# Key and value GEMMs by Strassen's scheme with seven half-size products in place of eight

**Profile.** The page is one execution under the profiler, slowest core; times in us unless marked ns, Lnnn a source line. Parts: engine busy times, 40 slices in busy tenths (PEclk is TensorE's granted clock), DMA queues, the critical chain, the costliest instruction groups (busy, mean ns, idle before and its releaser), DMA issues. The chain is left out here.

```text
span 1992.5 us, 46921 instructions
## 1 busy us (share of the span) xinstructions
PE 1912.3 (96%) x18846; PEld 1514.7 (76%) x18846; DVE 1053.3 (53%) x1813; ACT 706.5 (35%) x1145; POOL 443.8 (22%) x373
## 2 busy tenths in 40 slices
PE   8999999999998999999999899999799999999998
PEld 8988888888876777777776478888467777777787
DVE  6542322121125555555554566564678888884546
ACT  3221320111013444344344223333456676674211
POOL 0000000000002111111110333334456666651000
PEclk9999999999997999999999999999799999999999
DMA  6423544435277445445452445554754444532444
GB/s 227 147 107 127 169 148 156 148 104 198 86 278 283 165 192 220 170 193 217 166 199 76 165 169 190 189 189 162 219 168 138 145 144 147 152 112 105 144 144 141
DMA packets 171678, 328.74 MB, mean 165 GB/s; under 512 B 58320, under 2 KB 92752, under 8 KB 163344
## 3 DMA queue, kind: packets, MB, share of 16 engines
q1 hardware_dynamic: 169440, 326.05, 46.3%
q10 hardware_dynamic: 2096, 0.61, 0.1%
HBM read 200.25 MB, written 125.83 MB: 164 GB/s over the span
## 5 line engine op out<-in xcount | busy, mean ns | idle before, releaser
L1486 ACT ACTIVATE a_pt<-a_st_bank 128x1024 f32<-128x1024 f32 x128 | 131.2, 1025 | 267.3 <-PE a_st_bank L1535 267.3
L1831 POOL TENSOR_TENSOR a_sm<-a_sm,a_nmax 113x1024 f32<-113x1024 f32 x84 | 159.7, 1908 | 86.0 <-DVE a_nmax L1882 86.0
L1428 DVE TENSOR_REDUCE a_nmax<-a_s_bank 128x8 f32<-128x1024 f32 x122 | 149.2, 1223 | 12.8 <-PE a_s_bank L1523 6.3
L1398 POOL TENSOR_TENSOR wo_xin<-wo_xin,wo_gbias 128x1024 f32<-128x1024 f32 x16 | 38.1, 2382 | 362.1 <-DMA wo_xin<-in_x 362.1
L1876 DVE TENSOR_TENSOR a_sm<-a_s_bank,a_band 113x1024 f32<-113x1024 f32 x84 | 102.6, 1222 | 23.6 <-PE a_s_bank L2127 20.6
L227 PE MATMUL q_qb<-q_xt_hi,wq_hi 128*128 128x512 f32 (+1 forms) x320 | 111.6, 349 | 0.8 <-DVE wq_lo L169 0.8
L227 PE MATMUL q_qb<-q_xt_hi,wq_lo 128*128 128x512 f32 (+1 forms) x320 | 111.0, 347 | 0.0
L227 PE MATMUL q_qb<-q_xt_lo,wq_hi 128*128 128x512 f32 (+1 forms) x320 | 110.9, 347 | 0.0
L2127 PE MATMUL a_s_bank<-a_ks,a_qs 64*49 64x256 f32 x1344 | 96.2, 402 | 14.8 <-DVE a_sm L1876 8.8
L1228 PE MATMUL f_banks<-f_hi,f_xt_hi 128*128 128x512 f32 x256 | 105.7, 413 | 3.7 <-DVE f_x L1124 2.3
L1882 DVE TENSOR_REDUCE a_nmax<-a_sm 113x16 f32<-113x1024 f32 x84 | 102.5, 1220 | 2.9
(11 more groups left out here) (248 smaller groups left out, 4449.0 us busy)
## 6 DMA issues: line engine op xcount, KB each, us to landing
k<-raw SPq DMA_DIRECT2D x64, 256.0 KB, 2.5
a_qs<-q SPq DMA_DIRECT2D x16, 1024.0 KB, 5.5
a_ks<-k SPq DMA_DIRECT2D x16, 1024.0 KB, 7.4
a_vraw<-v SPq DMA_DIRECT2D x32, 304.0 KB
q_xin<-in_x SPq DMA_DIRECT2D x16, 512.0 KB, 4.5
q<-q_out_lo SPq DMA_DIRECT2D x32, 256.0 KB, 2.6
q<-q_out_hi SPq DMA_DIRECT2D x32, 256.0 KB, 2.7
kv_cin<-in_ctxT SPq DMA_DIRECT2D x16, 512.0 KB, 5.0
```

The source lines that it names most:

```text
L1398: pool.tensor_tensor(xin[:, k, :], xin[:, k, :], gbias[:], ALU.add).then_inc(based, 1)
L1428: dve.tensor_reduce(to, scores[:].rearrange("p b (h x) -> p b h x", h=4), X, ALU.max, negate=True).then_inc(maxed, 1)
L1486: act.activation(pt[:, s % 2], st_bank[:].rearrange("p b (h x) -> p (b h) x", h=4), ACT.Exp).then_inc(expd, 1)
L1831: pool.tensor_tensor(sm[live, k], sm[live, k], nmax[live, k, :].unsqueeze(2).to_broadcast([LIVE, 16, KEYS]), ALU.add).then_inc(shifted, 1)
```

**Old kernel.**

| what | value |
|---|---|
| time, median of 3 runs | 1990.04 us (1987.39 to 1990.24) |
| the profiled execution's own time | 1994.3 us |
| its span | 1992.5 us |
| granted TensorE clock, mean | 0.986 |
| PE (TensorE matmul) busy | 1912.3 us, 96% |
| PEld (TensorE weight load) busy | 1514.7 us, 76% |
| DVE (VectorE) busy | 1053.3 us, 53% |
| ACT (ScalarE) busy | 706.5 us, 35% |
| POOL (GpSimd) busy | 443.8 us, 22% |

**Task.**

```python
def _L0_xattn_ref(q, k, v, Wq, bq, Wk, bk, Wv, bv, interference, amp, Wo, bo):
    def proj(x, W, bias):
        y = x @ W.T + bias
        y = y.reshape(b, s, H, dk, M)
        return jnp.transpose(y, (0, 2, 1, 3, 4))
    qh, kh, vh = proj(q, Wq, bq), proj(k, Wk, bk), proj(v, Wv, bv)
    def interfere(x):
        return x + 0.1 * amp[0] * jnp.einsum('bhsdi,hij->bhsdj', x, interference)
    qh, kh, vh = (interfere(qh), interfere(kh), interfere(vh))
    ...
# k = v = ctx_4096: 2048 tokens x 1024; Wk and Wv: 1024 x 1024
```

**Change tried.** project_kv is replaced. The eight phases are four of keys and four of values, 512 tokens each. Each phase is a GEMM of 1024 x 1024 by 1024 x 512, cut into 2 x 2 blocks and done as seven products of half-size blocks in the Winograd form of Strassen's scheme, each still in three passes. The products of the keys use matmuls of 256 columns, those of the values 512. Products accumulate in PSUM on top of a running sum that ScalarE (keys) or VectorE (values) copies from bank to bank. Four sums of context blocks (T1 to T4) per phase and four sums of weight blocks (S1 to S4) per weight are new; T1 and T4 of most phases, S1, some of S4, and the low parts of C22 and C12 of the key phases are on GpSimd. The context is loaded again for the values, in rows of 1 KB instead of 512 bytes. DRAM's key tensor has another order of axes, two more weight rows are loaded during project_q, and attention0 takes its buffers at other addresses. One last value tile that attention0 stored before is now stored within the stage.

```diff
 def project_kv(nc, e):
+    PHASES, WEIGHTS = 8, 2
+    RING, HI_RING, COLS = 10, 3, 2 * P
+        bank_of = {0: zb, 1: zb, 2: wb, 3: zb, 4: xb, 5: wb, 6: xb}
...
         @block.gpsimd
         def _(pool):
-            for u in range(2):
-                pool.wait_ge(chi, u + 1)
-                pool.tensor_tensor(ct[1][:, slot(u)], source(u), ct[0][:, slot(u)].bitcast(F32),
-                                   ALU.subtract).then_inc(early_lo, 1)
...
+            def combine(n, which):
+                o = {k: source(7 * n + k) for k in range(7)}
+                if which == "T1":
+                    pool.wait_ge(combined["T3"], n + 1)
+                    pool.wait_ge(block_in[0], 16 * (n + 1))
+                    pool.tensor_tensor(o[3][:], o[3][:], o[0][:], ALU.subtract).then_inc(combined["T1"], 1)
+                else:
+                    pool.wait_ge(combined["T2"], n + 1)
+                    pool.wait_ge(block_in[1], 16 * (n + 1))
+                    pool.wait_ge(mm, product_done(7 * n + 6 - RING))
+                    pool.tensor_tensor(o[6][:], o[1][:], o[2][:], ALU.subtract).then_inc(combined["T4"], 1)
+            def result_lo(n, quad):
+                hi, lo = buffers(n, quad)
+                pool.wait_ge({"C22": c22_hi, "C12": c12_hi}[quad], n + 1)
+                pool.tensor_tensor(keys[lo][:].bitcast(F32R), keys[lo][:], keys[hi][:],
+                                   ALU.subtract).then_inc({"C22": c22_lo, "C12": c12_lo}[quad], 1)
...
+            for n in range(PHASES):
+                for i in range(7):
+                    if i == 0 and 0 < n < 4:
+                        result_lo(n - 1, "C12")
+                    if i == 4 and n != 3 and n + 1 < PHASES:
+                        combine(n + 1, "T1")
+                    if i == 5 and n != 3 and n + 1 < PHASES:
+                        combine(n + 1, "T4")
+                    if i == 6 and n < 3:
+                        result_lo(n, "C22")
+                    if n == 3:
+                        if i == 4:
+                            first_weight_sum(n // 4 + 1, 0)
...
         @block.vector
         def _(dve):
...
+            weight_lo(0, 0, 0)
+            operand_lo(0)
+            weight_lo(0, 0, 1)
...
+            weight_lo(0, 1, 0)
+            weight_lo(0, 1, 1)
+            operand_lo(1)
+            LOWS = {0: (), 1: (2,), 2: (3, 4), 3: (5,)}
+            for n in range(PHASES):
+                w, v = n // 4, n % 4
+                for i in range(7):
+                    T = 7 * n + i
+                    if T:
+                        take(*divmod(T - 1, 7), 1)
+                    if T == 0:
+                        for which in ("T3", "T2", "T4"):
+                            combine(0, which)
+                        third_weight(0, 0)
+                        second_weight(0, 0)
+                        fourth_weight(0)
+                    if T == 1:
+                        weight_lo(0, 2, 0)
+                        third_weight(0, 1)
+                        second_weight(0, 1)
+                        fourth_weight(1)
+                    if i == 4 and n + 1 < PHASES:
+                        combine(n + 1, "T3")
+                        combine(n + 1, "T2")
...
+                    for m in LOWS.get(T, (T + 2,)):
+                        if m < 7 * PHASES:
+                            operand_lo(m)
+                    if T == 1:
+                        weight_lo(0, 2, 1)
+                    if 2 <= T < 6:
+                        for h in range(2):
+                            weight_lo(0, T + 1, h)
...
+                    take(n, i, 0)
...
         @block.tensor
         def _(pe):
-            def keys(g, o):
-                n = NC * g + o
-                if n >= 4:
-                    pe.wait_ge(klo, n - 3)
-                three_passes(pe, by_tile(kb[:, o % 4, :]),
-                             lambda x, c: (wk.hi, wk.lo)[x][:, c, o * P:(o + 1) * P],
-                             lambda y, c: ct[y][:, base(g):base(g) + 4, c, :], range(NC)).then_inc(mm, 1)
...
+            def mark_written(pair, m):
+                pe.wait_ge(lo_done, m + 1)
+                for h in range(2):
+                    pe.matmul(pair[:, h, :], whi[0][:, 0, 0:P], chi[m][:, 0:2, :].rearrange("p c t -> p (c t)"),
+                              start=True, stop=True, skip_group_check=True)
+
+            def product(n, i, h):
+                m = 7 * n + i
+                pair = bank_of[i]
+                if h == 0:
+                    pe.wait_ge(lo_done, m + 1)
+                if n % 4 == 0:
+                    pe.wait_ge(w_lo, split_done(weight(n), i, h if keyed(n) else 1))
+                if i == 0 and n:
+                    pe.wait_ge(p5_out, 2 * n - 1 + h)
+                if i == 1:
+                    pe.wait_ge(copied_a, 2 * n + h + 1)
+                if i == 3:
+                    pe.wait_ge(c11_lo, 2 * n + h + 1)
+                if i == 4:
+                    pe.wait_ge(copied_b, 2 * n + h + 1)
+                if i == 6:
+                    pe.wait_ge(c22, 2 * n + h + 1)
+                opens = i in (0, 3)
+                if keyed(n):
+                    for q in (2 * h, 2 * h + 1):
+                        to = pair[:, h, (q % 2) * COLS:(q % 2 + 1) * COLS]
+                        for c in range(4):
+                            for x, y in ((0, 0), (0, 1), (1, 0)):
+                                a = pe.matmul(to, (whi, wlo)[x][i][:, c, q * P:(q + 1) * P],
+                                              (chi[m % HI_RING], low(m))[y][:, c, :], start=opens and q % 2 == c == x == y == 0,
+                                              stop=c == 3 and x == 1, skip_group_check=True)
+                else:
+                    for c in range(4):
+                        for y, x in ((0, 0), (0, 1), (1, 0)):
+                            a = pe.matmul(pair[:, h, :], (chi[m % HI_RING], low(m))[y][:, c, h * P:(h + 1) * P],
+                                          (whi, wlo)[x][i][:, c, :], start=opens and c == x == y == 0,
+                                          stop=c == 3 and y == 1, skip_group_check=True)
+                a.then_inc(mm, 1)
...
+            for r in range(4):
+                fill(("w", 0, r))
+            for n in range(PHASES):
+                for i in range(7):
...
+                    product(n, i, 0)
+                    for f in FILLS.get((T, 1), ()):
+                        fill(f)
+                    if n == PHASES - 1 and 1 <= i < 5:
+                        first_score(i - 1)
+                    if n == PHASES - 1 and i == 5:
+                        pe.wait_ge(maxed, 4)
+                        pe.transpose(fb[0:4 * UH, 0, 0:P], nmax[:], e.ident[:]).then_inc(turned, 1)
+                    product(n, i, 1)
...
-    e.k0 = dram("k0", [B, 32, 4, 32 * P])
+    e.k0 = dram("k0", [B, 4, 32, 32 * P])
```

More of the change, by code:

```diff
@@ L51 @@
 START = 32
-TOP = 229248
 def done(t):
@@ L296, in project_q @@
         mm = sem("q_mm"); qhi = sem("q_qhi"); qlo = sem("q_qlo")
-        e.wk_loaded = [later(e, nc, f"wk_loaded{r}") for r in range(RAW)]
+        e.wk_loaded = [later(e, nc, f"wk_loaded{r}") for r in range(6)]
         q_out = e.q_out = [later(e, nc, f"q_q_out{s}") for s in range(2)]
@@ L584, in project_kv @@
-        e.q_first, e.k_first = [q0, q1], [k0, k1]
[L585 to L597, removed]
@@ L604, in project_kv @@
-        row_in = sem("kv_row_in")
-        block = ctx.enter_context(nc.Block())
[L606 to L619, removed]
+        wsrc = [at(f"pj_wsrc{i}", LO_AT + 8192 * i, [P, 4, 512]) for i in range(7)]
@@ new lines, in project_kv @@
+        clo = [at(f"pj_clo{k}", src_at[k], [P, 4, COLS], F32R) for k in range(RING)]
+        chi = [at(f"pj_chi{k}", 55424 + 4096 * k, [P, 4, COLS], F32R) for k in range(HI_RING)]
+        a21, a22 = at("pj_a21", 22656, [P, 4, 512]), at("pj_a22", 30848, [P, 4, 512])
+        raw = at("pj_raw", 67712, [P, 2, D])
+        fold, bvf, bkf = e.fold, e.bvf, e.bkf
+        place_of = {"A": 14208, "B": 43136, "D": 51328, "X0": 39040, "X1": 6016, "X2": 10112}
+        keys = {k: at(f"pj_out_{k}", v, [P, 2, 4, P]) for k, v in place_of.items()}
@@ new lines, in project_kv @@
+        e.wo_hi = at("wo_hi", HI_AT, [P, NC, D], F32R)
+        banks = ps("pj_banks", [P, 8, 512])
+        zb, wb, xb, fb = banks[:, 0:2, :], banks[:, 2:4, :], banks[:, 4:6, :], banks[:, 6:8, :]
+        bank_of = {0: zb, 1: zb, 2: wb, 3: zb, 4: xb, 5: wb, 6: xb}
+        differences = sem("su_differences")
+        late_in = [sem(f"pj_late_in{r}") for r in range(2)]; raw_in = [sem(f"pj_raw_in{k}") for k in range(2)]
+        block_in = e.block_in
+        filled = sem("pj_filled"); emptied = sem("pj_emptied")
@@ new lines, in project_kv @@
+        c22_lo = sem("pj_c22_lo"); c12_lo = sem("pj_c12_lo"); c21_hi = sem("pj_c21_hi"); c21_lo = sem("pj_c21_lo")
+        stored = {k: (later(e, nc, f"pj_stored_{k}") if k in ("A", "X1", "X2") else sem(f"pj_stored_{k}")) for k in total}
```

(113 more changed lines are left out.)

680 lines of the change are left out of this document (455 added, 225 removed).

**Effect.** New time over old: 1.0062, so slower.

The changed kernel took 2000.94 us (median of 6 runs, 1996.73 to 2004.63), the kernel before 1988.75 us (6 runs, 1986.93 to 1990.24). The ratio is 1.0062, with a 95% interval of 1.0047 to 1.0077: slower by about 12 us. The forecast was 1970 us. All times in this part and the next that are read from a trace are of one execution; the profiled spans differ by 9.6 us (2002.1 and 1992.5), the medians by 12.2.

The account below looks back on a forecast made before the run. The prediction took TensorE to bound the kernel where the change acts. From 1990 us it took off 31 for matmuls and added 7 for first-phase waits and 6 for smaller costs, about 1971; it predicted 1970 us, range 1959 to 1985.

Parts of the forecast that it names:

- main term: Key and value GEMMs on TensorE: one product in eight removed, 31 us less on the path that sets the end.
- two terms for what goes against it: Key and value stage: TensorE waits 7 us in the first phase, and three smaller things cost about 6 us more.
- three smaller things: Writes that mark banks, weight change at the fifth phase, later row of maxima at the stage's end: about 6 us.
- The matmul sum: Key and value GEMMs: 341 us before; after, values 149 us and keys 161 us, so 31 us less.
- The first step that failed: First phase: about 37 us of dependent VectorE work makes TensorE wait 7 us, ahead of products 2 and 3.
- The second: Operand sums and low parts, off the critical path: GpSimd takes 2.37 us per 1024 elements, some 8 us per steady phase.
- The third: Bank-marking writes, the weight change at the fifth phase and the later row of maxima cost about 6 us.
- The rival: All 56 products: late sums make each wait 0.6 us, halving the clock in long stretches; about 2000 us, chance of slower 0.08.

Follow-up runs that it names:

- the fastest kernel tried: Changed kernel with three groups of transfers reordered, product 2's low part earlier, GpSimd's three first-phase sums on VectorE: 1977.32 us, ratio 0.9916 to the kernel before.

**Why the prediction was wrong.**

The forecast was 1970 us, faster by 19; it was 2001 us, slower by 12. (Its sum, 1990 - 31 + 7 + 6, is 1972 and not 1971, which changes nothing.) Its main term held. Its two terms for what goes against it, 7 us of waits in the first phase and 6 us for three smaller things, were 13 us together where the stage lost 39 us to waits and lower clock, and some 4 more at its end. The largest single cause that the runs isolate is the order of transfers on SyncE's one queue: another order, alone, gave 11.7 us back, 10 of them in phases 1, 3 and 4 (phases and products are counted from 0). The second is that VectorE and GpSimd hold each other up.

**The matmul sum held.** The forecast said that 256-column matmuls come every 120 ns and 512-column ones every 222, and that 31 us go. Measured, an undisturbed key product takes 5.76 us (48 x 120 ns) and a value product 5.44 (24 x 227 ns), 314 us for all 56. Before it was 1536 matmuls at 443 in 100 us, 347 us. 33 us went.

**The first step that failed: that the first phase has some 37 us of VectorE work and makes TensorE wait 7 us.** The phase lost 16 us. VectorE was busy 55.4 of its 63.6 us: 32 operations of 1024 elements a partition took 51.7 us where 1.22 us each would be 39, and taking results out of the banks came to 6 more. Six of the 32 took 3.3 to 3.5 us, each beside an operation of GpSimd, 12.8 us above their price. TensorE stood 7.0 us ahead of product 2, whose operand's low part was behind three sums for a later half, and from 255 to 265 us the clock was 0.55. With this one low part put ahead of the sums, products 1 and 2 took 19.1 us together in place of 21.8, but the phase was as long (60.8 us) as in a run that left it alone (60.5). So the wait that the forecast looked for is there, but VectorE's total is what the runs point to: it was busy 55 us in the phases of 59 to 64 us, and 50 and 52 us in the two of 57.

**The second: that GpSimd's operations cost 2.37 us each and lie off the path.** That price came from a kernel in which VectorE did not want SBUF at the same time. Here GpSimd's sum took 3.4 us, and the VectorE operation of two SBUF inputs that stood beside it 3.3 in place of 1.22: both end as if they had taken turns. An operation with one input in PSUM kept its 0.68 us; two of them, shown as one row of 1.27 us, lie within a GpSimd operation from 381.38 to 384.60 us:

```profile
382.27 1.27 DVE L996 TENSOR_TENSOR pj_out_X<-pj_banks,pj_out_X 128x512 f32<-128x512 f32 x2
```

Offloading one sum thus cost VectorE 2.1 us to spare it 1.2. With GpSimd's three sums of the first phase put on VectorE, all of them took 1.22 us and VectorE's busy time in the phase fell from 55.0 to 50.4 us. The Trainium skill, GPSIMD Engine Reference, section Key points, says that GpSimd shares its SBUF interfaces with VectorE and contends with VectorE instructions that have two SBUF inputs; the trace agrees, 3.3 against 1.22 us. With the four steady operations of each phase moved to VectorE instead, the first phase became 6.4 us shorter, and the stage as a whole did not (386.8 us from its first product to attention, 385.8 without the move), since phases 1 and 3 then waited longer for loads: 14.0 us for a context block in place of 8.8, and 12.0 for a weight row in place of 8.3.

**The third, and the largest: the 6 us for the bank marks, the weight change and the later row of maxima, with no term for the transfer queue.** The weight change alone cost 6.6 us and the end of the stage 4. And every context block, weight row and result goes through SyncE's queue in program order. Ten key stores fill 10.6 to 13.0 us of it at the start of phases 1 to 4, and a store that waits for its low part holds all behind it: in the key phases the queue stood 21.1, 20.8 and 8.8 us for GpSimd's low parts of C22. These rows are SyncE's waits in the changed kernel from 225 to 420 us:

```profile
SPq L765 <- POOL pj_out_X L866: 21.1, 1, 21.1
SPq L765 <- POOL pj_out_B L866: 20.8, 1, 20.8
...
SPq L765 <- POOL pj_out_A L866: 8.8, 1, 8.8
```

GpSimd's speed is not behind these: with the same low parts on VectorE the queue stood 22.0, 21.1 and 8.7 us. SyncE reaches the store long before its low part is due. No run moved these stores, so what their standing costs is not shown.

So a weight row that TensorE needed in phase 3 was issued at 402.8 us, 15 us into the phase. TensorE waited 8.3 us for it, and at 405 to 415 us the clock was 0.66: 10 of the 14 us that phase 3 lost. Moving this one row ahead of the stores only handed the wait to the next row (5.3 us; ratio to the kernel before 1.0039). Moving both rows, two early rows and one store of each phase, without a change to any byte or any engine's work, shortened the way from the first product to attention from 384.1 to 372.5 us and took the kernel from 1.0031 to 0.9937 of the time before: faster than the kernel that the change replaced.

**The weight change stays.** Its 6.6 us were there in every run: the last key product takes 9.1 us to the start of the first value product, and that one 8.7. No experiment aimed at them. The trace shows what TensorE waits for in the first of the two, 3.2 us up to 450.27 us, VectorE's rows there:

```profile
445.63 3.40 DVE L970 TENSOR_TENSOR pj_out_D<-pj_out_D,pj_out_X 128x1024 fp32r<-128x1024 f32 x1
448.96 3.48 DVE L940 TENSOR_TENSOR pj_wlo<-pj_wsrc,pj_whi 128x1024 fp32r<-128x1024 f32 x3
```

The first of the three low parts in the second row, which ends at 450.2 us, is the one that the first value product needs. Ahead of it stands the low part of a key result, which only a store needs, at 3.40 us beside a GpSimd sum (444.58 to 447.94 us). The other order was not tried.

**The rival.** The way to a slower kernel was named as late sums in all 56 products and a clock that halves for long. Its 2000 us was right, its mechanism only in part, so the agreement of the number is luck: phases 5 to 7 had no wait at all, and 36 of the 39 us sat in eight products of phases 0, 3 and 4. The clock's part was real: 0.87 from 223 to 300 us and 0.95 from 400 to 500.

The account closes: -33 for matmuls, +39 in phases 0 to 4, +3 ahead of the first product (a wait of 1.2 us and a piece of lower clock that the other runs did not have), +4 between the last product and attention's first matmul (8.5 us, before 4.7), -4 for waits that the stage had before, is +9; attention starts 8.7 us later. In the fastest kernel tried (0.9916) 19.5 of the 39 us are still there, 9.6 of them in the first phase and 6.6 at the weight change.

**What to carry to other kernels.**

When an algorithm takes a share off a saturated engine, price the waits by the order of the queues and not by the busy shares: list, for each transfer that the fast engine needs, what stands ahead of it in its queue and what those wait for. Issue loads ahead of stores that are not urgent, and when the first repair only moves the wait to the next item, move the group. Before giving work with two SBUF inputs to GpSimd, look whether VectorE runs such work at that time; here it then cost VectorE more (2.1 us) than doing it (1.2 us). And compare a stage from its own first instruction on, with a run that leaves it alone beside it: here a phase moved by 3 us without an edit.

**What the runs showed of the hardware that was not expected.**

- VectorE and GpSimd, both on SBUF operands of 128x1024 float32, did not overlap: 1.22 and 2.37 us alone, 3.3 and 3.4 us side by side. With GpSimd idle the same VectorE sums took 1.22 us.
- An issue on SyncE's queue is not free: each key store of the changed kernel, of 240 or 512 KB, took 0.4 to 1.9 us of it, and ten in a row 12.6 us.
- An edit in one stage cost 12 to 15 us in another, 900 us later. In the two runs in which VectorE executed 30 instructions more in the key and value stage, it restarted behind a loop's branch in the second attention after 3.9 and 3.6 us in the one and 5.1 and 3.8 in the other, where it is 0.3 us in all the others. The profile counts 42 and 41 instruction transfers on one queue in them, and 31 in the changed kernel and the other four variants. The Trainium skill, Advanced Engine Details and Errata, section ISA Cache, gives an instruction cache of two lines of 256 instructions on engines other than TensorE. No run here shows the cache itself. That a loop's fit in those lines explains the restart is an inference from this; no run moved the loop alone.
